# Decoder layers on eight cores: nineteen filler matmuls between self attention and the experts are left out

### What is the reference?

```python
x = _layernorm(x + _L0_attn_ref(x, ...))           # state-space scan
x = _layernorm(x + _L0_xattn_ref(ctx_1024, x, ...))
x = _layernorm(x + _L0_ffn_ref(x, ...))
x = _layernorm(x + _L1_attn_ref(x, W_key, W_query, W_value, W_proj))      # causal self attention
x = _layernorm(x + _L1_xattn_ref(x, ctx_1024, ctx_1024, mask, wq, ...))   # cross attention
x = _layernorm(x + _L1_ffn_ref(x, ...))                                   # shared expert + 8 experts, top 2
...
h = jnp.einsum('td,ehd->teh', x_flat, experts_w1)
expert_out = jnp.einsum('teh,edh->ted', jax.nn.silu(h), experts_w2)
selected = jnp.einsum('ted,te->td', expert_out, gates)
return (shared + selected).reshape(B, S, D)
```

### Which lines change?

Five calls of `keep_warm` are taken out, 3 + 6 + 5 + 2 + 3 = 19 matmuls of 128x512. All other instructions, their order and their waits stay; the calls ahead of this stretch stay too.

```diff
             for u in range(NU):
                 pe.wait_ge(pvs_ready, 2 + u)
                 turn_values(1, u).then_inc(pvT_ps, 1)
-            keep_warm(3, 0)
             for u in range(NU):
                 pe.wait_ge(attq_ready, 2 + u)
                 turn_weighed(1, u).then_inc(attT_ps, 1)
...
                 attended(1, u).then_inc(res_ps[3], 1)
 
-            keep_warm(6, 7)
             for u in range(NU):
                 pe.wait_ge(x_ready[3], u + 1)
...
-            keep_warm(5, 0)
             turn_weights(0)
             weigh_context(0)
-            keep_warm(2, 0)
             turn_rows(0)
             turn_weights(1)
             project_context(0)
             weigh_context(1)
-            keep_warm(3, 1)
             turn_rows(1)
             turn_x5(0)
```

### Where does the old version spend its time?

How to read it: one execution, slowest core, us unless ns; L and a number is a source line. 1 busy time by engine, 2 the same in 40 slices (tenths; PEclk the granted TensorE clock), 3 DMA queues, 4 the chain that set the end, 5 groups by cost and what they waited for, 6 DMA issues and landing times.

```text
span 159.9 us, 3090 instructions; the slowest of 8 cores (156.6 to 159.9 us)
## 1 busy us (share of the span) xinstructions
PE 143.9 (90%) x1169; PEld 95.0 (59%) x1169; DVE 87.7 (55%) x304; ACT 74.7 (47%) x156; POOL 38.1 (24%) x58
## 2 busy tenths in 40 slices
PE   0799999998997897989999899998998999999990
PEld 0337356666653463554234355663576999999990
DVE  0092479666489978174996951425953742221143
ACT  3168794589104545236646549721363542223410
POOL 8100184124730003059303338102000100000011
PEclk9999999999999999699999959999999998999999
DMA  4599600099999300000000000000000000000001
GB/s 114 136 269 310 234 4 2 7 234 300 324 313 357 160 0 4 0 0 0 0 4 6 2 2 2 4 0 4 0 0 0 2 4 0 0 4 0 0 2 33
DMA packets 2873, 11.34 MB, mean 71 GB/s; under 512 B 473, under 2 KB 1321, under 8 KB 2346
## 3 DMA queue, kind: packets, MB, share of 16 engines
q1 hardware_dynamic: 2570, 10.88, 22.0%
q10 hardware_dynamic: 288, 0.26, 0.5%
HBM read 10.98 MB, written 0.13 MB: 69 GB/s over the span
## 4 chain that ended last, share of the span: by engine, by line
PE 63%; DVE 18%; issue 6%; ACT 5%; POOL 4%; DMA 2%; POOLq 0%; DVEq 0%; ACTq 0%
PE bank L1520 10%; PE bank L1532 9%; PE bank L1045 4%; PE bank L1362 4%; PE bank L1341 3%; PE bank L1301 3%; DVE conv_mem L725 3%; PE bank L1274 3%; DMA w_in<-in_w_in 2%; PE bank L1077 2%; POOL rstd L405 2%; PE bank L1283 2%; PE bank L1119 2%; DVE x L708 2%; DVE hid_mem L845 2%
## 5 line engine op out<-in xcount | busy, mean ns | idle before, releaser
L405 POOL TENSOR_TENSOR rstd<-var,minus_half 128x2 f32<-128x2 f32 (+1 forms) x12 | 7.5, 625 | 72.9 <-DVE var L702 72.8
L1045 PE MATMUL bank<-warm 128*128 128x512 bf16 x86 | 23.3, 385 | 0.0
L463 ACT ACTIVATE level_mem<-bank 128x512 f32<-128x512 f32 (+2 forms) x30 | 12.7, 435 | 21.7 <-PE bank L1520 19.4
L1520 PE MATMUL bank<-x5T,experts 128*128 128x128 f32 x144 | 19.5, 280 | 0.5 <-ACT x5T L463 0.5
L1532 PE MATMUL bank<-experts,level_mem 128*128 128x128 f32 x144 | 19.1, 279 | 0.0
L896 DVE CUSTOM_DVE_ANT_0 level_mem<-bank,s_pack_sel 128x512 bf16<-128x512 f32 (+1 forms) x32 | 16.4, 553 | 4.1 <-PE bank L1301 4.0
L1520 PEld LDWEIGHTS bank<-x5T,experts 128*128 128x128 f32 x144 | 17.8, 195 | 0.6 <-issue 0.6
L1532 PEld LDWEIGHTS bank<-experts,level_mem 128*128 128x128 f32 x144 | 17.8, 196 | 0.0
L1001 DVE SCALAR_TENSOR_TENSOR hq_mem<-bank,gates,hq_mem 128x128 f32<-128x128 f32 x16 | 5.6, 350 | 18.6 <-PE bank L1532 18.6
L1045 PEld LDWEIGHTS bank<-warm 128*128 128x128 bf16 x86 | 7.9, 98 | 8.0 <-issue 0.9
L463 ACT ACTIVATE decay_mem<-bank 128x896 f32<-128x896 f32 (+1 forms) x12 | 9.7, 823 | 4.7 <-PE bank L1341 3.4
(11 more groups left out here) (250 smaller groups left out, 271.6 us busy)
## 6 DMA issues: line engine op xcount, KB each, us to landing
experts<-in_w SPq DMA_DIRECT2D x3, 1536.0 KB, 19.7
s_pack_sel<-in_pack_sel SPq DMA_DIRECT2D x1, 1712.0 KB, 10.6
s_pack_ffn<-in_pack_ffn SPq DMA_DIRECT2D x1, 768.0 KB, 8.8
s_pack_cross<-in_pack_cross SPq DMA_DIRECT2D x1, 748.0 KB, 11.6
s_pack_lev<-in_pack_lev SPq DMA_DIRECT2D x1, 576.0 KB, 5.9
s_pack_mem<-in_pack_mem SPq DMA_DIRECT2D x1, 576.0 KB, 12.3
s_pack_out<-in_pack_out SPq DMA_DIRECT2D x1, 384.0 KB, 9.8
s_pack_bc<-in_pack_bc SPq DMA_DIRECT2D x1, 320.0 KB, 5.1
```

The source lines that it names most:

```text
L405: pool.tensor_tensor(rstd[:, k - 1, tt], var[:, k - 1, tt], minus_half[:, tt], ALU.pow).then_inc(rstd_ready[k - 1], 1)
L463: return nc.scalar.activation(out_, in_, func, **kw)
L1045: mmul(bank[free][:], warm[:, 0:P], warm[:], start=True, stop=True)
L1520: last = mmul(dst[:, c * P:(c + 1) * P], experts[:, e, c * P:(c + 1) * P], x5T[:, u * P:(u + 1) * P], start=True, stop=True)
```

### How long did it take before?

| what | value |
|---|---|
| time, median of 3 runs | 161.26 us (159.87 to 161.82) |
| profiled execution: its own time | 161.73 us |
| profiled execution: span on the slowest core | 159.9 us (all cores: 156.6 to 159.9) |
| TensorE (PE) busy | 143.9 us, 90% of the span |
| VectorE (DVE) / ScalarE (ACT) / GpSimd (POOL) busy | 87.7 / 74.7 / 38.1 us |
| all fillers, L1045 | 86 matmuls, 23.3 us busy |
| mean granted TensorE clock of the cores | 0.973 to 1.000 |
| chain that ended last | PE 63%, DVE 18%, issue 6%, ACT 5%, POOL 4%, DMA 2% |

### What did the forecast say?

No engine was taken as full from 105.6 to 121.8 us: two units pass a chain of small steps on four engines, each waiting for the last. 161.26 - 0.4 + 3.2 gave about 164.1 us, 161.6 to 166.6 in 8 of 10 cases.

### Faster or slower?

Slower: a run takes 4.2% more time than it did.

| | before | after |
|---|---|---|
| time, median of 4 runs each | 161.43 us (159.87 to 161.82) | 168.1 us (167.13 to 169.56) |
| ratio to before | | 1.0425, 95% interval 1.036 to 1.049 |
| profiled execution: time / span of the slowest core | 161.73 / 159.9 us | 167.13 / 165.3 us |

The kernel is slower by 6.7 us. In some executions, of any kernel here, one die's clock is disturbed; ratios and times of single executions leave these out and medians of all runs hold them, so the kernel with six fillers back has one timed execution to go by, with its profile read on the undisturbed die alone, and the one with nine back has two.

The account below looks back on a forecast made before the run.

Parts of the forecast that it names:

- the clock would fall on every core, and the experts might begin low: Stretch from 105.6 to 121.8 us: without fillers TensorE's clock should fall to 1.2 GHz, perhaps still low when the experts begin.
- about 6 us more idle time behind the fall: Stretch from 105.6 to 121.8 us: without the 19 fillers, TensorE idle for about 6 us more of it.
- the large products: Two large products of cross attention, 1.26 + 1.08 us, would grow by 1.7 us at the low clock.
- the clock can rise again between, since the slower matmuls fill the gaps: Within the stretch: slower matmuls fill the gaps, the clock can recover, so 3.2 us is taken instead of 3.7.
- 3.7 us for a clock that stays low throughout: Cross attention and first experts all at the low clock: 1.7 + 1.0 + 1.0 us of loss.
- the small turns and products, 1.0 us: Small turns and products around the two large products of cross attention: 1.0 us allowed for the low clock.
- the experts, 1.0 us: First experts behind the stretch: 1.0 us allowed for beginning at the low clock.
- the gain, 0.4 us: Two groups of three fillers on the chain, 0.65 us each, partly replacing a VectorE wait: removal gains 0.4 us.

### Why was the prediction right in direction and wrong in size?

The change took nineteen filler matmuls out of the waits of TensorE between self attention and the experts. The forecast was 164.1 us, 161.6 to 166.6, most likely within 2% of before. The kernel took 168.1 us against 161.43, ratio 1.0425 (1.036 to 1.049): slower, as the sum said, but by more than double.

**Main cause.** The granted clock of TensorE fell from 2.4 to 1.2 GHz on all eight cores, on seven in the wait for the last normalisation of self attention and on one some 2 us behind it. On the core that set the time it stayed low for 24 us (0.50 in every stretch from 108 to 131 us), and the work of TensorE in that time lies on the chain that ended last. The eight cores, which run the same program, show the price: from the turn of the rows into cross attention to the first expert matmul the chain took 12.8 us on the two cores whose clock was back after some 7 us, 15.0 us on the one with 17 us, and 16.25 or 16.26 us on the five with 24 us; before, it took 11.70 or 11.71 us on all eight. With the nineteen fillers put back as matmuls of 8 columns, so that order and waits are those of before but TensorE has hardly any work in the waits, the kernel took 167.21 us and its clock fell on all eight cores too. So it is not the instructions at those places that count but that TensorE works there. The Trainium skill, page "TensorE: Matmul & The Clock Gate", section "What's actually happening", says that the throttled clock is the default state and that activity releases it; the fall agrees, with 0.50 in the stretches behind the 1.5 us of waiting ahead of 108 us. The release came late here: the clock was at 0.50 until 131.5 us with TensorE shown busy for 3.3 to 4.0 us of every 4 us.

**Right: the clock would fall on every core, and the experts might begin low.** It did. Six of eight cores were still low at 122 us; on the slowest the experts began at 124.90 us and the clock rose at 131.5 us. The forecast put about 6 us more idle time behind the fall, which was too much: at full clock the nineteen fillers fill about 4.1 us (an estimate, from 0.65 us for three), and TensorE was idle for 1.75 of 17 us in this stretch before and for 3.96 of 21 us after.

**Right: the large products.** The forecast had 1.7 us for the two large products of cross attention. They went from 1.26 + 1.08 to 2.30 + 1.93 us, 1.9 us more.

**Wrong: "the clock can rise again between, since the slower matmuls fill the gaps".** This step took 0.5 us off. Slower matmuls did fill the gaps, TensorE was shown busy for 3.3 to 4.0 us of every 4 us, and the clock stayed low all the same on most cores. It came back within some 7 us on two cores only, and these ended at 158.0 and 159.6 us; one was low for 17 us and ended at 160.4 us; the five that stayed low for about 24 us ended at 162.9 to 165.3 us. Nor would the sum have been right without this step: it had 3.7 us for a clock that stays low throughout, and on the slowest core that cost 6.8 us, by the terms below. With ten of the fillers back in cross attention the clock fell on every core but was back on every core by 118 us, and the kernel took 163.56 us, ratio 1.020 (1.011 to 1.029). The forecast was close to the time of that kernel, which has the fall and the early return.

**Mis-sized: the small turns and products, 1.0 us.** From the turn of the rows into cross attention to the first expert matmul the chain took 121.79 - 110.08 = 11.71 us before and 124.90 - 108.65 = 16.25 us after, 4.54 us more; less the 1.9 us of the large products, 2.65 us are left. Of these 1.64 us lie between the first scores and the turn of the weights: 114.90 - 110.41 = 4.49 us before and 115.25 - 109.12 = 6.13 us after. Before, the chain there was the first unit's scores and then the softmax of VectorE and ScalarE, and TensorE did the second unit's scores and four further products beside it. After, the slower first scores made the softmax end 0.9 us later. But TensorE, with 3.53 + 0.43 + 0.72 + 0.72 + 0.72 = 6.12 us of its own work at half clock, came to the turn another 0.7 us behind that: work that the softmax had hidden became the chain. The other 1.0 us are spread over the small turns and products up to the experts. The forecast's 1.0 us was an allowance for which it read no row.

**Mis-sized: the experts, 1.0 us.** From the first expert matmul to the first `down`, 121.79 to 125.42 before and 124.90 to 131.43 after, the chain took 3.63 and 6.53 us, 2.9 us more. Some was given back: the core of before ran a later part of the experts at a clock of 0.81, which the core of after did not, and from first expert matmul to last `down` the difference is 2.27 us (30.50 and 32.77). The sum, 4.54 + 2.27 = 6.81 us, compares one core of one execution with another, and is close to the 6.7 us between the medians. (The spans of the two profiled executions differ by 5.4 us, since the core of after came to this stretch 1.4 us earlier: the core of before had been at half clock twice ahead of it, at 66 and at 93 us, the core of after once.)

**Mis-sized: the gain, 0.4 us.** The forecast counted two groups of three fillers that stood on the chain, 0.65 us each. Without the first group, around the last products of self attention, the chain from those products to the turn of the rows took 108.65 - 103.42 = 5.23 us, and with it 110.08 - 104.72 = 5.36 us: 0.13 us gained. Without the second, ahead of the last turn in cross attention, nothing was gained: at full clock VectorE's two steps that are waited for there took 0.66 us up to the turn, and the fillers 0.68 us. With only the ten fillers of cross attention out, the core whose clock never fell took 11.70 us for the stretch that takes 11.71 us with them. So at full clock these ten cost nothing, and all nineteen about 0.1 us.

**What stays open.** Why the clock came back in 7 us on two cores and only in the experts on the other six isn't shown; they run the same program, at slightly different times against each other. With the first nine fillers back and the ten of cross attention out, seven cores ended at 157.2 to 159.8 us and one at 165.5 us, on which the clock had fallen at 117 us and stayed low until 131 us. Which core it will be, the trace before doesn't tell.

### What carries over to other kernels?

A filler that ends before the wait behind it costs nothing on the chain at full clock, so the question to ask of its removal is what the clock does for the rest of the kernel. Price a fall of the clock as lasting into the next stretch in which TensorE works without a break (6.6 us into it on the slowest core here), and scale all work of TensorE, that beside the chain too: work that another engine had hidden can become the chain. On eight cores the time is that of the core on which the clock stayed low longest, so a typical core says little.

### What did the runs show of the hardware that was not expected?

- Half clock held through 6 us of unbroken expert matmuls: on the slowest core TensorE was busy without a gap from 124.9 us, and the clock rose at 131.5 us.
- Fillers can also bring the clock back: with ten of them behind the fall, all eight cores were at 1.00 by 118 us; without them six were still low at 122 us. At half clock five of them took 2.24 us on the chain; at full clock, in the kernel before, the five took 1.25 us and ended before the wait behind them did.
- In the kernel before the granted clock was 0.81 for some 4 to 5 us from 133 or 134 us on, in the experts, on all four cores of one die and none of the other. The Trainium skill, page "TensorE: Matmul & The Clock Gate", section "Seeing it yourself", tells of a limit of 13/16 for a whole die once three of its cores run dense matmuls. The level and the die agree. The page also says that it holds while the load lasts, and here it ended at 138 us on the slowest core, with the experts running on to 152 us.
